# Retention stage: order of the state's products and the heads' transposes on TensorE, and of the output's hi part and the squares on ScalarE

**Profile.** One profiled execution on the slowest core, in us unless ns is written; L12 is line 12 of the kernel. 1 busy time (PEld: TensorE's weight loads), 2 busy tenths in 40 slices (PEclk: granted clock), 3 DMA queues, 4 the chain that ended last, 5 costly groups with the idle time before them and its releaser, 6 DMA issues.

```text
span 457.9 us, 8603 instructions
## 1 busy us (share of the span) xinstructions
PE 442.5 (97%) x2818; PEld 373.4 (82%) x2818; DVE 282.1 (62%) x534; ACT 209.5 (46%) x389; POOL 177.4 (39%) x173
## 2 busy tenths in 40 slices
PE   8999999999999999999989998997999999999997
PEld 4778888888888897677768986875888888888886
DVE  5646765565555588967876687554545555555546
ACT  4673434334344324353466666744433434434432
POOL 5225522222233125688787694421222222212210
PEclk9999999999999999999999999998999999999999
DMA  8315442345543110000002231420624324334202
GB/s 265 109 51 162 106 138 103 81 152 155 198 144 98 48 45 3 1 1 2 2 0 87 73 96 36 127 73 3 181 84 149 92 81 148 92 88 141 93 24 93
DMA packets 46667, 41.49 MB, mean 91 GB/s; under 512 B 4320, under 2 KB 37360, under 8 KB 46640
## 3 DMA queue, kind: packets, MB, share of 16 engines
q1 hardware_dynamic: 46336, 40.92, 29.8%
q10 hardware_dynamic: 304, 0.21, 0.2%
HBM read 39.94 MB, written 1.18 MB: 90 GB/s over the span
## 4 chain that ended last, share of the span: by engine, by line
PE 78%; DVE 11%; POOL 3%; issue 3%; ACT 3%; DMA 1%; DVEq 0%; POOLq 0%; ACTq 0%; SPq 0%
PE ps L455 25%; PE ps L457 24%; PE ps L459 24%; DVE y L1166 2%; PE ps L465 1%; POOL f L1622 1%; DVE stats L1156 1%; DVE att L1412 1%; PE ps L769 1%; DMA raw_gu<-in_fc_w 1%; PE ps L800 1%; DVE hid L1248 1%; DVE hT_lo L1257 1%; DVE yT_lo L1181 1%; DVE hT_lo L1326 1%
## 5 line engine op out<-in xcount | busy, mean ns | idle before, releaser
L455 PE MATMUL ps<-yT_hi,gu_hi 128*128 128x512 f32 (+1 forms) x308 | 122.8, 399 | 0.0
L457 PE MATMUL ps<-yT_hi,gu_lo 128*128 128x512 f32 (+1 forms) x308 | 121.8, 395 | 0.0
L459 PE MATMUL ps<-yT_lo,gu_hi 128*128 128x512 f32 (+1 forms) x308 | 121.8, 395 | 0.0
L1257 DVE TENSOR_TENSOR hT_lo<-hid,hT_hi 128x512 fp32r<-128x512 f32 x71 | 64.8, 912 | 72.8 <-ACT hT_hi L963 72.8
L455 PE MATMUL ps<-d_hi,hT_hi 128*128 128x256 f32 x336 | 95.7, 285 | 1.4 <-DVE hT_lo L1257 1.0
L457 PE MATMUL ps<-d_hi,hT_lo 128*128 128x256 f32 x336 | 95.0, 283 | 0.0
L459 PE MATMUL ps<-d_lo,hT_hi 128*128 128x256 f32 x336 | 94.9, 283 | 0.0
L1554 POOL TENSOR_TENSOR d_lo<-raw_d,d_hi 128x256 fp32r<-128x256 f32 x50 | 41.1, 822 | 124.3 <-ACT d_hi L915 124.2
L1546 POOL TENSOR_TENSOR gu_lo<-raw_gu,gu_hi 128x512 fp32r<-128x512 f32 x34 | 44.6, 1314 | 84.9 <-ACT gu_hi L909 82.9
L1245 DVE TENSOR_TENSOR sw<-sg,bc 128x512 f32<-128x512 f32 x63 | 45.7, 725 | 42.8 <-ACT sg L942 42.8
L459 PEld LDWEIGHTS ps<-yT_lo,gu_hi 128*128 128x128 f32 x308 | 58.6, 190 | 13.3
(11 more groups left out here) (157 smaller groups left out, 544.0 us busy)
## 6 DMA issues: line engine op xcount, KB each, us to landing
bc<-comb_T SPq DMA_DIRECT2D x64, 256.0 KB, 3.5
raw_gu<-in_Wg SPq DMA_DIRECT2D x32, 128.0 KB, 2.9
raw_gu<-in_Wu SPq DMA_DIRECT2D x32, 128.0 KB, 2.9
raw_d<-in_Wd SPq DMA_DIRECT2D x32, 128.0 KB, 2.1
raw_gu<-in_fc_w SPq DMA_DIRECT2D x16, 128.0 KB, 2.6
raw_d<-in_fc_w SPq DMA_DIRECT2D x16, 128.0 KB, 2.2
x<-in_x SPq DMA_DIRECT2D x4, 256.0 KB, 3.5
cos_t<-in_cos_t SPq DMA_DIRECT2D x4, 256.0 KB, 3.9
```

What stands on the lines that cost most here:

```text
L455: nc.tensor.matmul(dst, w_hi, m_hi, start=start, stop=False, skip_group_check=True)
L457: nc.tensor.matmul(dst, w_lo, m_hi, start=False, stop=False, skip_group_check=True)
L459: last = nc.tensor.matmul(dst, w_hi, m_lo, start=False, stop=stop, skip_group_check=True)
L1257: nc.vector.tensor_tensor(hT_lo[:, j, slot], hid[:, j], hT_hi[:, j, slot].bitcast(F32), ALU.subtract).then_inc(hlo_done, 1)
```

**Old kernel.**

- time, median of 3 runs: 458.72 us (458.66 to 458.81)
- the profiled execution's own time: 459.99 us
- its span in the profile: 457.9 us
- TensorE (PE) busy: 442.5 us, 97%
- VectorE (DVE) busy: 282.1 us, 62%
- ScalarE (ACT) busy: 209.5 us, 46%
- GpSimd (POOL) busy: 177.4 us, 39%
- the chain that ended last: TensorE's share: 78%
- PE busy from 204 to 212 us, inside retention: 7.97 of 8.00 us
- PE busy from 228 to 236 us, in retention's last step: 6.29 of 8.00 us

**Task.**

```python
x = x + 0.5 * ffn(layernorm(x))            # mixture of experts
# retention, on layernorm(x)
h = rms(x, retn_norm_w)
q, k, v, g = h @ q_w, (h @ k_w) * Dh ** -0.5, h @ v_w, h @ g_w
qr, kr = theta_shift(q, sin, cos), theta_shift(k, sin, cos)     # per head
qk = einsum('bhsd,bhtd->bhst', qr, kr) * mask                   # decay mask, causal
qk = qk / clip(abs(sum(qk, -1)), 1.0)
o = einsum('bhst,bhtd->bhsd', qk, v)
o = (silu(g) * rms(o)) @ out_w
x = x + o
x = x + gelu(rms(x, final_norm_w) @ fc1_w + fc1_b) @ fc2_w + fc2_b
...
x = x + 0.5 * ffn(layernorm(x))            # mixture of experts again
```

**Patch.** For tiles 2 to 7 TensorE issues the state's products of a tile ahead of the transposes of its heads; tiles 3 and 7 have no state's products. The wait for the rotated heads, `qkp_done`, is also put ahead of both. On ScalarE `head_of_output(t)`, which makes `aT_hi` from the transposed gated output, moves from the start of step t + 3 to the end of step t + 2, ahead of `squares(t + 1)`. For the last three tiles' outputs, made in the MLP's part, nothing changes.

```diff
@@ TensorE, retention() @@
                 for s in range(T):
-                    heads_transposed(s)
-                    state_product(s)
+                    if s < 2:
+                        heads_transposed(s)
+                        state_product(s)
+                    else:
+                        pe.wait_ge(qkp_done, s + 1)
+                        state_product(s)
+                        heads_transposed(s)
@@ ScalarE, retention() @@
                 for s in range(T):
-                    if s >= 3:
-                        head_of_output(s - 3)
                     keep_heads(s)
...
                         keep_v(s + 1)
                     else:
                         head_of_tokens(2, 0, final_w)
+                    if 2 <= s < T - 1:
+                        head_of_output(s - 2)
                     if s >= 1:
                         squares(s - 1)
```

**Estimate beforehand.** TensorE was taken to bound retention from step 2 to step 6. The base 458.72 us plus 1.05 us at step 2 and about 0.05 us gave 459.8 us, range 459.2 to 460.2.

**After the run.** About level: a run takes 0.23% more time than it did.

The change made the kernel slower: 459.76 us median (22 runs) against 458.65 us for the kernel before (22 runs on the same chip), a ratio of 1.0023 with a 95% interval of 1.0012 to 1.0034, or +1.1 us. Executions of either kernel fall in two groups by TensorE's mean granted clock, about 1.00 or about 0.995, so a difference of 1 us is only read inside a group. Of the kernel after, the 5 executions at the higher clock have a median of 458.21 us and the 17 at the lower one 459.83 us. The 29 executions of the kernel before that ran beside the first experiments split into 457.44 us (14) and 458.77 us (15). So the change costs 0.8 us in the group at the higher clock and 1.1 us in the other.

A forecast was written before the change was run, and what follows sets the result against it.

The forecast's parts named there:

- The wait for the gate, then the copy behind the products: TensorE, step 2: products still start at 188.10 after the gate copy; transposes, heads' copy and q/k projection come 1.05 us later.
- It reaches the end: Step 2's +1.05 us lies on TensorE's own path, which bounds retention from step 2 to 6, so it reaches the end.
- Steps 4 to 6 cost 0 to 0.1 us each: Steps 4 to 6: an output projection fills the time, the heads' copy ends narrowly ahead of the q/k projection; 0 to 0.1 us a step.
- ScalarE's hi part gains nothing, the later squares lose nothing: ScalarE: hi still waits for the output's transposes; squares come 0.3 to 0.6 us later, but VectorE takes them after the lo part.
- Step 7's slip: Step 7: the heads' copy may slip 0.2 us, hidden behind VectorE.
- The way to a faster kernel that was named: Step 2's delay absorbed at retention's end, earlier hi saves 0.1 us in five output projections: 458.2 us; over 0.2% faster, chance 0.05.

The follow-up runs named there:

- the first experiments: ScalarE's part alone (458.69 us), the whole change with step 2's old order (457.30 us), step 2's new order alone (459.81 us); kernel before 458.67 us.

**Why the prediction was right.**

The main cause of the +1.1 us is TensorE's order at step 2. The stretch of retention named here runs from the start of the heads' transposes of step 1 to the start of the transposes of y in step 7. With the state's products ahead of the heads' transposes at step 2 alone, and nothing else changed, the kernel took 459.81 us against 458.67 us, and the stretch grew by 1.07 us; with the whole change it grew by 1.13 us; with both parts of the change and the old order kept at step 2, it grew by 0.04 us.

- **The wait for the gate, then the copy behind the products.** The forecast said that the products would wait for ScalarE to keep the gate, start where they always had, and push the transposes, ScalarE's copy and the q/k projection by 1.05 us. The traces show it: counted from the transposes of step 1, the step-2 transposes start at 9.60 us instead of 8.54 us (+1.06) and the projection at 10.88 us instead of 9.83 us (+1.05). That the sum is met to the hundredth is partly luck, as two small errors cancel: the products start 0.04 us later than before (9.06 us against 9.02), and from their start to the transposes' it was 0.54 us, where 0.57 had been worked out. The loss has two parts. With the products waiting for v alone, in place of v and the gate, the projection came 0.26 us sooner and the stretch was 0.31 us shorter. The rest is 0.79 us: the products, put first, still start 0.25 us after the time at which the transposes started before, just behind v, and the transposes start 0.54 us after them. It falls on the path because the projection writes the PSUM bank from which ScalarE copies the heads, and at step 2 nothing stands between. The Trainium skill, "Perfetto Trace Analysis", section "Matmuls", advises rotating independent groups of matmuls through banks, so that one is emptied while the next is made; here transposes and projection share bank 0, and the trace shows the price, 0.69 us of idle TensorE while ScalarE empties it.
- **It reaches the end.** The forecast took TensorE to be the path from step 2 to step 6. The shift of the projection, 1.05 us, is +1.13 us at the transposes of y in step 7, and the measured time is +1.1 us. Within the executions at the higher clock the whole kernel is only 0.8 us slower. So some 0.3 us does not reach the end there; where it goes stays open, as no execution of the kernel before was profiled at that clock.
- **Steps 4 to 6 cost 0 to 0.1 us each.** Measured: 0.04 us for the three together with ScalarE's part, in the run that kept the old order at step 2, with 0.20 us between the end of the copy and the projection, as forecast. The output projection, 0.8 us of matmuls, is what hides the later copy there. Nor do the products wait for the gate at these steps, as the output's transposes stand ahead of them in both kernels; at step 6 it is these that idle, 0.36 us in both.
- **ScalarE's hi part gains nothing, the later squares lose nothing.** The move of the hi part on ScalarE alone gave 458.69 against 458.67 us and a stretch 0.01 us longer. The hi part waits for TensorE's transposes, so a better place in ScalarE's queue is worth nothing: it started 0.03 to 0.04 us after their end in both kernels. The squares moved by about 0.6 us beyond the common shift ahead of steps 3, 4, 5 and 7, the top of the forecast's 0.3 to 0.6, but by 0.93 us ahead of step 6, which is outside it. VectorE took them up no later in any of these steps, though ahead of step 6 only 0.09 us after they ended. So the outcome was right and this size was not.
- **Step 7's slip stays hidden.** A slip of the heads' copy by 0.2 us had been forecast, hidden behind VectorE. The copy now follows the squares, and the scores come 0.13 us later than the common shift (+1.26 counted from the transposes of step 1, where the transposes of y come +1.13), without effect on VectorE's part that follows.
- **The size.** 459.8 us was forecast and 459.76 us measured. That closeness owes something to the median: the forecast's base, 458.72 us, came from three executions whose times all lie with the lower clock's group, and 17 of the 22 executions of the changed kernel do too. The other 5, at the higher granted clock, gave 458.21 us, which the forecast did not consider, and which lies below its range. The way to a faster kernel that was named, a delay absorbed at the end of retention, did not happen in retention: counted from the same mark in step 1, VectorE's statistics, the norm on GpSimd and the transposes of y behind them come 1.12 to 1.13 us later.

**What to carry to other kernels.**

When two groups of instructions swap places on the engine that sets the time, look at each step for what stands behind the second group. Here the same swap is free at the steps where 0.8 us of other work hides the copy behind it, and costs 1.05 us at the one step of the pipeline's start that lacks this work. Check also what the group that goes first waits for: if its operand comes late, the wait that the other group covered becomes idle time, 0.36 us here. A semaphore that counts two tensors makes it wait for both, also for the one that it doesn't read; that was 0.26 us of it. And moving an instruction ahead in the queue of an engine that has slack gains nothing if it is released by another engine, as the hi part was here.

**What the runs showed of the hardware.**

The granted clock after a pause of TensorE differs between executions of one kernel and is worth more than this change: with TensorE idle 2.4 us at about 314 to 316 us, one profiled execution shows 0.66 over the next 4 us and another 1.00, and the whole times stand 1.3 us apart by mean clock in the kernel before (457.44 and 458.77 us) and 1.6 us in the kernel after (458.21 and 459.83 us). How often the lower value comes differs from kernel to kernel in these runs (15 of 29 before, 17 of 22 with the change, 2 of 12 with step 2's old order kept); no run tells whether that is chance or instruction timing. So for the kernel with step 2's old order kept, a comparison of 12 runs by the median alone read a gain of 0.18% where the times within each clock differ by 0.2 us or less, in opposite directions.

Near 261 us the issue of one weight transfer took 0.66 to 1.28 us instead of 0.33 to 0.42 in each of six traces, and transfers issued 1 to 2 us ahead of it landed late. ScalarE waited for one of these earlier transfers, and not for the one whose issue was long. In two traces it was the load that the path needs first: it landed 4.1 us after its issue in the kernel before and 3.8 us with ScalarE's part alone, ScalarE waited 1.10 and 0.77 us for it, and the stretch from the transposes of y to the table load near 310 us took 76.7 and 76.3 us. In the four traces with TensorE's order changed that load landed within 2.0 to 2.8 us, the next one late (3.4 to 4.0 us), and the stretch took 75.4 to 75.5 us. The two profiled executions with the long stretch took 1.2 and 0.9 us more than the median of their kernels at the same clock, so they look like exceptions and not like the rule for their order of instructions. No run here shows why one load or the other is late.
